# Second attention: even heads' scores one block ahead, value projection beside the scores, output sums taken at the front of a chunk's third block

## The edit

The scores of the two head groups become separate steps. Those of the even heads are computed one block ahead of those of the odd heads. The value projection, formerly four matmuls of 512 columns, is cut into matmuls of 64 columns that stand between the score matmuls and use the other half of the PE's rows. The transposes of the weights now work on 64 rows at a time, which gives the transposed weights another order. On ACT the copy of the transposed weights comes at the end of the block whose transposes it follows, in place of the next block's start; one copy of the next chunk's input moves from DVE to ACT. On POOL a block's division comes in the block itself. On DVE the output sums of the chunk before are taken at the start of the third block, no longer within the second. The orders of the smaller steps follow. The core of the diff:

```diff
-            def scores(c, par, j, first=False):
+            def scores(c, j, h, values=None):
                 n = c * CHUNK_BLOCKS + j
...
-                if not first:
-                    pe.wait_ge(att2_e_ready, n)
+                after(pe, att2_e_ready, 2 * (n - 1) + (h + 1))
                 pe.sem_inc(pe_gate, 1)
+                at = slice(h * SEQ, (h + 1) * SEQ)
                 for half in range(2):
-                    for h in range(2):
-                        at = slice(h * SEQ, (h + 1) * SEQ)
-                        mm(score_heads[h][half * SEQ:(half + 1) * SEQ, :], ident_bf[at, at], mask_bf[at, :],
-                           start=True, stop=False, skip_group_check=True)
+                    mm(score_heads[h][half * SEQ:(half + 1) * SEQ, :], ident_bf[at, at], mask_bf[at, :],
+                       start=True, stop=False, skip_group_check=True)
                 for p in range(PAIRS):
                     for half in range(2):
...
+                        ins = mm(score_heads[h][half * SEQ:(half + 1) * SEQ, p * SEQ:(p + 1) * SEQ],
+                                 qr[par][p][at, toks], kT2[par][at, toks],
+                                 start=False, stop=(p == PAIRS - 1), skip_group_check=True)
+                    if p == PAIRS - 1:
+                        ins.then_inc(att2_s_done, 1)
+                    if values:
+                        value_part(*values, 1 - h, p)
+
+            def value_part(c, j, r, p):
+                at = slice(r * D, (r + 1) * D)
+                for h in range(2):
+                    ins = mm(values_ps[r][h * SEQ:(h + 1) * SEQ, p * D:(p + 1) * D],
+                             vT2[c % 2][at, (2 * j + r) * SEQ:(2 * j + r + 1) * SEQ], wo_w[at, h, p],
+                             start=(p == 0), stop=(p == PAIRS - 1), skip_group_check=True)
...
             def weights_T(c, j, values_ps=values_ps, vw_read=1):
...
-                for half in range(2):
-                    if vw_read:
-                        pe.wait_ge(vw_ready, (n + 1) * 2 + half + 1)
-                    for p in range(half * 4, half * 4 + 4):
-                        ins = nc.tensor.transpose(values_ps[half][:, (p % 4) * P:(p % 4 + 1) * P],
-                                                  p_sc[:, j % 2, p * P:(p + 1) * P], ident[:])
-                    ins.then_inc(pT_done, 1)
+                if vw_read:
+                    pe.wait_ge(vw_ready, (n + 2) * 2)
+                pe.sem_inc(pe_gate, 1)
+                for p in range(PAIRS):
+                    for r in range(2):
+                        at = slice(r * SEQ, (r + 1) * SEQ)
+                        ins = nc.tensor.transpose(values_ps[r][:, p * SEQ:(p + 1) * SEQ],
+                                                  p_sc[at, j % 2, p * P:(p + 1) * P], ident[at, at])
...
             def phase(b, j, par, prev, front, more):        # PE
                 f = b + 1
-                scores(b, par, j, not prev and j == 0)
+                scores_values(b, j, 1, (b, j))
                 if j < 3 and front:
                     queries(f, 1 - par, 2 * j + 2)
+                    q_norms(f, 2 * j + 1)
...
-                value_proj(b, par, j, prev or j >= 2)
...
+                if j < 3 or front:
+                    scores_values(*lag(b, j, -1), 0, (b, j))
...
+                if prev or j >= 1:
+                    weights_T(*lag(b, j, 1))
                 if prev or j >= 2:
                     values_out(*lag(b, j, 2))
...
             def phase(b, j, par, prev, front, more):        # ACT
                 f = b + 1
-                if prev or j >= 2:
-                    copy_pT(*lag(b, j, 2), not prev and j < 4)
...
+                softmax_exp(b, j, 0)
...
+                copy_vw(b, j, 0)
                 if j == 3 and front:
                     copy_kT(f, 1 - par)
-                copy_vw(b, j)
+                softmax_exp(b, j, 1)
+                copy_vw(b, j, 1)
+                if j == 2 and more:
+                    chunk_high(f + 1, par)
                 if j < 3 and front:
                     square(f, 2 * j + 3)
...
+                if prev or j >= 1:
+                    copy_pT(*lag(b, j, 1), not prev and j < 3)
...
             def phase(b, j, par, prev, front, more):        # DVE
                 f = b + 1
-                scores_max(b, j)
+                if j == 2 and prev:
+                    take_out(b - 1)
+                scores_max(b, j, 1)
...
+                if j < 3 or front:
+                    scores_max(*lag(b, j, -1), 0)
...
-                    if prev:
-                        take_out(b - 1)
...
+                softmax_sum(b, j, not prev and j < 2)
```

More of the change, by code:

```diff
@@ L386, in build @@
         gxT_ready = sem("gxT_ready")
+        gxT_high = sem("gxT_high")
         kn_done = sem("kn_done")
@@ L515, in lag @@
         def lag(b, j, back):
-            return (b, j - back) if j >= back else (b - 1, j - back + CHUNK_BLOCKS)
+            return divmod(b * CHUNK_BLOCKS + j - back, CHUNK_BLOCKS)
         def flat(ap):
@@ L810, in heads, with q_root @@
                 return p_sc[:, j % 2].rearrange("p (h s) -> p h s", s=SEQ)
-            def q_root(c, par, steps):
+            def q_root(c, par):
                 pool.wait_ge(q_rms_in, c + 1)
-                for step in steps:
+                for step in range(NEWTON_STEPS):
                     order(pool.tensor_tensor(q_root_t, q_root_y, q_root_y, ALU.mult))
@@ L881, in phase @@
             def phase(b, j):
-                if j == 3 and b + 1 < CHUNKS:
-                    q_root(b + 1, (b + 1) % 2, range(1))
-                exp_bias(b, b % 2, j)
+                exp_bias(b, j, 1)
                 if j == 0 and b > 1:
                     out_norm(b - 2)
+                if j == 2 and b > 0:
+                    out_rows(b - 1)
+                if j == 3 and b + 1 < CHUNKS:
+                    q_root(b + 1, (b + 1) % 2)
+                if b + 1 < CHUNKS or j < 3:
+                    exp_bias(*lag(b, j, -1), 0)
+                if j == 0 and b + 1 < CHUNKS:
+                    key_square(b + 1)
                 if j == 2 and b + 1 < CHUNKS:
                     key_finish(b + 1)
-                if j == 3 and b + 1 < CHUNKS:
-                    q_root(b + 1, (b + 1) % 2, range(1, NEWTON_STEPS))
                 if b == CHUNKS - 1:
@@ L894, in phase @@
                     if j == 3:
+                        gap_power(0)
+                        rows_scale(1)
                         weight_rest(0)
[L896 to L906, removed]
+                        weight_low(0)
+                softmax_divide(b, j)
             key_square(0)
@@ L910, in _ @@
             ln_root(ROT_NORMS)
-            q_root(0, 0, range(NEWTON_STEPS))
+            q_root(0, 0)
+            exp_bias(0, 0, 0)
             for b in range(CHUNKS):
@@ L1268, in _ @@
             pe.wait_ge(moe_w_ready, 1)
-            def scores(c, par, j, first=False):
+            def scores(c, j, h, values=None):
                 n = c * CHUNK_BLOCKS + j
-                if j == 0:
+                par = c % 2
+                if j == 0 and h == 0:
                     pe.wait_ge(kT_ready, c + 1)
                     pe.wait_ge(q_sum_ready, (c + 1) * PAIRS)
-                if not first:
-                    pe.wait_ge(att2_e_ready, n)
+                after(pe, att2_e_ready, 2 * (n - 1) + (h + 1))
@@ L1283, in scores @@
                 for p in range(PAIRS):
                     for half in range(2):
[L1285 to L1290, removed]
@@ L1291, in scores @@
-                ins.then_inc(att2_s_done, 1)
-            def value_proj(c, par, j, free=True):
-                if j == 0:
-                    pe.wait_ge(vT_ready, c + 1)
[L1297 to L1306, removed]
+                        toks = slice((2 * j + half) * SEQ, (2 * j + half + 1) * SEQ)
@@ new lines, in scores @@
+                        ins = mm(score_heads[h][half * SEQ:(half + 1) * SEQ, p * SEQ:(p + 1) * SEQ],
[11 more added lines that the diff above has]
+                             start=(p == 0), stop=(p == PAIRS - 1), skip_group_check=True)
+                if p == PAIRS - 1:
+                    ins.then_inc(vw_done, 1)
@@ L1308, in weights_T, with value_free, scores_values @@
+            def value_free(c, j, r):
+                n = c * CHUNK_BLOCKS + j
+                if j == 0 and r == 0:
+                    pe.wait_ge(vT_ready, c + 1)
+                if n > 1:
+                    pe.wait_ge(pT_ready, (n - 2) * 2 + (r + 1))
+            def scores_values(c, j, h, values):
+                value_free(*values, 1 - h)
+                scores(c, j, h, values)
             def weights_T(c, j, values_ps=values_ps, vw_read=1):
@@ L1399, in phase @@
                 f = b + 1
-                scores(b, par, j, not prev and j == 0)
+                scores_values(b, j, 1, (b, j))
                 if j < 3 and front:
                     queries(f, 1 - par, 2 * j + 2)
+                    q_norms(f, 2 * j + 1)
```

(103 more changed lines are left out.)

36 lines of the change are left out of this document (10 added, 26 removed).

## The computation

```python
def _L1_attn_ref(x, wq, wkv, wo, q_norm_w, k_norm_w):
    q = x @ wq.T
    kv = x @ wkv.T
    k, v = (kv[..., :64], kv[..., 64:])
    ...
    q = _rmsnorm(_rope(q), q_norm_w)
    k = _rmsnorm(_rope(k), k_norm_w)
    ...
    scores = jnp.einsum('bqgtd,bqgsd->bqgts', q, k) * scale
    scores = jnp.where(mask[None, None, None], scores, NEG)
    attn = jax.nn.softmax(scores, axis=-1)
    out = jnp.einsum('bqgts,bqgsd->bqgtd', attn, v)
    out = out.transpose(0, 3, 1, 2, 4).reshape(Bx, Tx, 16 * 64)
    return out @ wo.T
# then h = _layernorm(h + out)
```

## Where the time went without the edit

| what | value |
|---|---|
| time, median of 3 | 2233.86 us (2233.07 to 2235.92) |
| the profiled execution: its time, its span | 2234.25 us, 2232.4 us |
| PE matmul busy | 2109.0 us (94%) |
| DVE busy | 1494.5 us (67%) |
| ACT busy | 1245.9 us (56%) |
| POOL busy | 477.7 us (21%) |
| chain that ended last | PE 70%, POOL 10%, issue 10%, DVE 6%, ACT 4% |

### One profiled run, no edit

One profiled execution on the slowest core, in us unless ns is written; L12 is line 12 of the kernel. 1 busy time (PEld: TensorE's weight loads), 2 busy tenths in 40 slices (PEclk: granted clock), 3 DMA queues, 4 the chain that ended last, 5 costly groups with the idle time before them and its releaser, 6 DMA issues.

```text
span 2232.4 us, 45743 instructions
## 1 busy us (share of the span) xinstructions
PE 2109.0 (94%) x17072; PEld 1593.9 (71%) x17072; DVE 1494.5 (67%) x2529; ACT 1245.9 (56%) x2695; POOL 477.7 (21%) x806
## 2 busy tenths in 40 slices
PE   6999999999999999999999999998899789997797
PEld 4777777787777777778777777775555566665565
DVE  4666676666666667666666666675666668786465
ACT  2555555555555555555555555554665278888665
POOL 3100000100000000010000001003776335555433
PEclk9999999999999999999999999999999789999799
DMA  3000000000000000000000000000000000000000
GB/s 104 4 2 3 4 2 3 2 4 3 2 4 2 4 4 2 3 2 4 3 2 4 2 3 4 1 1 1 1 2 1 1 2 2 2 3 2 2 9 14
DMA packets 58209, 12.17 MB, mean 5 GB/s; under 512 B 55183, under 2 KB 56911, under 8 KB 57807
## 3 DMA queue, kind: packets, MB, share of 16 engines
q1 hardware_dynamic: 58063, 10.15, 2.6%
HBM read 9.09 MB, written 1.05 MB: 5 GB/s over the span
## 4 chain that ended last, share of the span: by engine, by line
PE 70%; POOL 10%; issue 10%; DVE 6%; ACT 4%; SPq 0%; DMA 0%; POOLq 0%; DVEq 0%; ACTq 0%
PE bank L989 21%; PE bank L982 15%; PE bank L984 14%; PE bank L974 7%; PE bank L966 2%; POOL p_sc L839 2%; PE bank L1288 2%; POOL p_sc L751 1%; PE bank L1316 1%; DVE p_max L2390 1%; PE bank L1174 1%; ACT p_sc L1812 1%; DVE p_sum L2395 1%; POOL ln_rstd L733 1%; DVE bank L2418 1%
## 5 line engine op out<-in xcount | busy, mean ns | idle before, releaser
L2034 DVE SCALAR_TENSOR_TENSOR prod_bd<-bank,neg_b,abar 128x450 f32<-128x450 f32 x684 | 468.6, 685 | 441.3 <-PE bank L989 429.3
L1558 ACT ACTIVATE ah_sb<-bank 128x450 f32<-128x450 f32 x684 | 373.8, 546 | 632.3 <-PE bank L984 632.1
L989 PE MATMUL bank<-ah_sb,w_s 128*128 128x450 f32 x1368 | 628.8, 541 | 0.0
L982 PEld LDWEIGHTS bank<-mix,h_sb 128*128 128x128 f32 x2736 | 466.1, 189 | 192.7 <-issue 178.2
L982 PE MATMUL bank<-mix,h_sb 128*128 128x150 f32 x2736 | 581.2, 294 | 0.7 <-ACT h_sb L1554 0.7
L984 PE MATMUL bank<-mix,h_sb 97*128 97x150 f32 x2736 | 574.8, 291 | 0.0
L1554 ACT ACTIVATE h_sb<-bank 128x512 f32<-128x512 f32 (+1 forms) x684 | 406.4, 595 | 65.7 <-PE bank L974 39.4
L984 PEld LDWEIGHTS bank<-mix,h_sb 97*128 97x128 f32 x2736 | 436.5, 190 | 0.0
L974 PE MATMUL bank<-w_hl,y_hl 128*128 128x512 f32 (+1 forms) x684 | 423.8, 620 | 7.2 <-DVE y_hl L2026 7.2
L2043 DVE TENSOR_REDUCE sT<-prod_bd 128x900 f32 (+1 forms) x342 | 372.7, 1090 | 40.6 <-DVE prod_bd L2034 16.2
L599 POOL COPY pT<-p_sc 75x144 f32<-75x144 f32 x172 | 52.0, 330 | 1032.7 <-PE bank L966 1026.7
(11 more groups left out here) (373 smaller groups left out, 2513.2 us busy)
## 6 DMA issues: line engine op xcount, KB each, us to landing
p_sc<-in_x_dram SPq DMA_DIRECT2D x42, 56.2 KB, 2.0
p_sc<-in_x_dram SPq DMA_DIRECT2D x44, 28.1 KB, 2.4
lat_w<-in_lat_w_dram SPq DMA_DIRECT2D x1, 1024.0 KB, 5.1
vw<-in_q_w_dram SPq DMA_DIRECT2D x1, 1024.0 KB, 5.7
out_dram<-hN SPq DMA_DIRECT2D x8, 128.0 KB, 1.9
rows<-in_rows_dram SPq DMA_DIRECT2D x1, 516.0 KB, 3.6
pT<-in_w_blocks_dram SPq DMA_DIRECT2D x1, 512.0 KB
vw<-in_e_w_dram SPq DMA_DIRECT2D x1, 512.0 KB, 5.1
```

What stands on the lines that cost most here:

```text
L982: nc.tensor.matmul(ah_ps[pair][:, at:at + 2 * V], h0_sb[:, k % 2, 0, chans], mix[:, 0], start=(q == 0), stop=False, skip_group_check=True)
L989: nc.tensor.matmul(z_ps[pair][:, 0:PAIR_V], w1_s[:], ah_sb[:, pair, :], start=True, stop=True).then_inc(z_done, 1)
L1558: nc.scalar.activation(ah_sb[:, pair, :], ah_ps[pair][:, 0:PAIR_V], ACT.Copy).then_inc(ah_ready, 1)
L2034: vec.scalar_tensor_tensor(prod[:, k % 2, pair].rearrange("p (j v) -> p j v", v=V), z_ps[pair][:, 0:PAIR_V].rearrange("p (j v) -> p j v", ...
```

## Expected

With the ring through POOL's division cut, PE's own work was to set the pace: -2.8 + 0.6 + 0.4 = -1.8 us per full chunk, seven times -12.6, last chunk -4, extra scores +1, together -16: 2218 us, range 2208 to 2232.

## Timing with the edit

Run time went down by 1.4%.

| what | before | after |
|---|---|---|
| time, median (lowest to highest) | 2234.07 us (2233.07 to 2235.92, 4 runs) | 2204.05 us (2199.65 to 2204.29, 4 runs) |
| ratio, 95% interval | | 0.986 [0.9843, 0.9877] |
| profiled execution: time, span | 2234.25, 2232.4 us | 2199.65, 2197.9 us |
| chain that ended last | PE 70%, POOL 10% | PE 78%, POOL 6% |

The kernel became 30.0 us faster. The profiled execution of the changed kernel is its fastest of four, so the two traces differ by 34.5 us of span, some 4 us more than the medians. Measured again beside the experiments, the kernel before took 2226.3 to 2228.8 us in seven of twenty runs and 2230.8 to 2235.7 us in the others; against the seven the gain would be 22 to 25 us.

The account below looks back on a forecast made before the run.

Parts of the forecast that it names:

- The division is on PE's way, and the change takes it off: Second attention: PE waits for POOL's division before the weights' transposes, 13.8 us in 180 us; the change gives most of a block.
- the ring: Second attention, 9.1 us a block: scores, row maximum, exponentials, sum, division, transposes, next scores follow one another; the change cuts it.
- ACT's 28.4 busy us of 32: Full chunks of the second attention, before the change: exponentials were said to fill ACT to 28.4 of 32 us.
- PE's own work grows by 0.6 us a chunk: PE in each full chunk: its own work sets the pace after the change and adds 0.6 us to the sum.
- nothing for the transposes: Transposes of the weights on PE: same volume in twice as many instructions, counted as zero.
- 0.15 us a block for the masks: Masks on PE: four side by side in 0.24 us become two and two, about +0.15 us a block.
- 2.8 us of waits go, about 0.4 us of small new ones come: PE's waits per full chunk of 37.2 us: 2.8 us vanish, about 0.4 us appear since ACT's load stands near PE's.
- the copy that moved to it: One copy of 0.6 us a chunk moves to ACT, which then stands at 33.4 us near PE's 35 us.
- About 1 us from each block of the last chunk: Last chunk, without query work: the ring alone rules, and four blocks each lose about 1 us, -4 us.
- The 1 us allowed for the extra scores ahead of the first block: Start of the second attention: the extra scores ahead of the first block cost 1 us.
- The strongest other way: Sixteen half-height transposes each pay a full weight load, 2.0 us not 1.02: about 2248 us; chance of slower by over 0.2%: 0.13.

## Afterwards

### Why the prediction missed

The prediction was 2218 us, within 2208 to 2232; measured were 2204.05 us. The direction was right and the gain, 30.0 us against 16, was nearly double.

**The main cause, stated outright.** Before, every block ended in a wait of PE for POOL's division of the softmax weights. In a full chunk the chain of work went around once a block, 9.1 us:

```profile
1911.92 1.92 POOL p_sc L839
...
1913.88 1.09 PE bank L1316 x8
...
1915.31 0.98 PE bank L1288 x64
...
1916.32 1.29 DVE p_max L2390 x2
1917.61 0.61 DVE bank L2418
...
1919.44 1.22 DVE p_sum L2395
...
1921.02 1.91 POOL p_sc L839
```

That is division, transposes, masks and scores, maxima, rotation, sum, division. With the even heads' scores a block early and the sum and division in the block itself, the division is done well ahead of its transposes (at 1895.94 us, the transposes at 1901.69 us). The number that shows it: a delay of 1.23 us put before each division cost the kernel before 44.9 us (39 us is 32 times the delay) and the changed kernel 2.3 us.

**"The division is on PE's way, and the change takes it off": right.** PE waited 13.8 us for it in 180 us before, and not at all after. But the prediction had the exponentials among the steps of the ring, and in the full chunks they weren't: those of the block whose sum starts at 1919.44 us had ended at 1914.63 us. What joined one block's maxima to the other's sum was DVE's list, in which the sum stood behind maxima and rotations. It also read ACT's 28.4 busy us of 32 as exponentials; they are all of ACT's work.

**"PE's own work grows by 0.6 us a chunk": the step that failed.** The prediction said that with the ring cut PE's own work sets the pace, and that held: after the change the chain of a steady lap lies on PE. But it had the size of that work wrong, and its sign. It counted nothing for the transposes and 0.15 us a block for the masks. Masks, scores and value projection now take 2.52 us a block where they took 2.29 us, so 0.23 us more. But the sixteen transposes on 64 rows took 0.64 us instead of 1.02. These two make 0.6 us less a chunk (4 times 0.15). By PE's whole busy time in a steady lap the work fell by 1.0 us, from 34.13 to 33.09, where the sum had it growing by 0.6 us: 1.6 us a chunk. The waits were mis-sized by 0.6 us the other way, see below, so that the lap gave 2.86 us (37.17 to 34.31) against 1.8 predicted, over 7 us in seven chunks. With the eight full transposes put back into the changed kernel the steady lap grew by 1.02 us, all of it PE's busy time: the small transposes are the whole fall. How much of it shows in the time is less sure: the median grew by only 1.7 us, within the spread, the trace, counted from the start of the second attention's stage on, by 6.0 us.

The Trainium skill (TensorEngine Tiling (Array Packing), section "Key Properties") says that different tiles can load weights and multiply in parallel. The traces fit this: two transposes on the two row halves took 80 ns a pair (0.64 us by 8), where one full transpose took 128 ns (1.02 by 8), and the first value matmul started 0.02 us after the masks on the other row half. It didn't make the score steps cheaper: masks, scores and values took 2.52 us a block against 2.29.

**"2.8 us of waits go, about 0.4 us of small new ones come": mis-sized, but not the cause.** PE was idle for 3.0 us of a steady lap before and 1.2 us after, so 1.8 us went and not 2.4. What the remaining waits are for, one of 0.8 us before masks and one of 0.4 us before transposes, the profile doesn't name. ACT is the second full engine; the copy that moved to it, 0.6 us a chunk, found room. The prediction had this right: ACT had 33.4 busy us in a lap of 34.3.

**"About 1 us from each block of the last chunk": too small by half.** That stretch gave 8.5 us, not 4; three blocks of it came 10.9 us apart before and 8.3 us after. There PE has little to do, and ACT went from 23.4 busy us in 32 to 30.2. The prediction looked at this gap of ACT and then took only a part of it. It said that there the ring rules alone, and here the exponentials did belong to it: in the chain of work from 2055 to 2088 us before, they are the largest part, 36.8%, and PE's masks at 2066.49 us had waited 1.91 us for them. After the change the even scores no longer wait for the odd exponentials of the block before. That this gave the 8.5 us, and that nearly full ACT sets the pace there now, is argued from these numbers and wasn't tested apart: the chain of after names no cause for 23% of that window.

**What the prediction left out: the clock.** In the trace before, two laps ran 3.9 and 1.4 us longer than the other four, with a granted clock of 0.89 to 0.92 in windows inside them. After, the two longest exceeded the others by 0.3 and 0.4 us, and the clock was 1.00 from 1820 us to the last chunk: some 4.5 us of the 21.7 that six laps gave. These stretches are partly chance: over twenty later runs the kernel before took 2226.3 to 2235.7 us, its shortest at a mean granted clock of 0.980 and its longest at 0.976. The one trace of it is of a long run (2234.25 us), so where the short ones gained 6 to 8 us is open. The 1 us allowed for the extra scores ahead of the first block doesn't show: the start of the stage took 50.5 us after and 48.0 before, but 46.9 and 47.8 us in two variants of the changed kernel that compute the same extra scores. The Trainium skill (TensorE: Matmul & The Clock Gate, section "What's actually happening") says that the clock is set by how busy TensorE has recently been; these traces go that way in the large, PE being busy 29.0 to 30.7 of 32 us before and 30.4 to 31.6 after in the full chunks, but windows with 29.0 us busy had the full clock too.

**The strongest other way, each of the sixteen transposes paying a full load (2.0 us), didn't occur**: they took 0.64 us.

**The sum over all.** Of the 14 us by which the gain was missed, PE's work and the waits in the laps account for over 7 us and the last chunk for 4.5 us. The rest, some 2 us, isn't placed: the clock and the untouched work, which the prediction left out, each moved by more than that between runs, and what they gave is luck.

**What was tried of the parts alone.** Small transposes alone in the kernel before: 2237.3 us, 0.2% slower. The sum alone earlier: 2251.6 us. Split score steps without the lead: 2290.0 us. None of these is the gain, and in the last one, where the value copies were moved too, all of it is lost. The lead with the sum left late, and the interleaving of the value projection by itself, weren't tried; that the lead and the earlier sum are needed together is therefore argued from the two failures, and not shown.

### What to carry to other kernels

When an engine waits once a round for the end of a chain through other engines, delay that chain on purpose by a known amount: if all of it arrives in the time, the chain sets the pace, and an order that gives it a round of slack can be worth more than cheaper instructions on it, as here (30 us against nothing). Read from the chain which steps are on it: a step may be joined to the next only by its place in an engine's list. Before moving one step earlier in an in-order list, write down what it pushes back; here an earlier sum alone turned one wait into two others. And where such a ring goes, size the gain by the work that the fullest engine still has (PE's 33.1 us in a lap that became 34.3; ACT's 23.4 of 32 us in the last chunk), each engine's new instruction shapes costed one by one. Compare traces from the first touched instruction on: here the untouched work moved by up to 6.7 us from trace to trace.

### What the runs showed of the hardware that wasn't expected

Sixteen fp32 transposes of 64 rows by 128 columns, alternating between the two row halves, took 0.64 us; eight of 128 by 128 took 0.97 to 1.02 us for the same data.

A small saving on PE in front of a wait can be lost to the clock. With small transposes alone, PE busy 28.1 to 29.0 of 32 us, the granted clock fell to 0.95 in every second window (a short stretch at 1.2 GHz, the rest at 2.4) and the laps with such a stretch took 38.2 us instead of 36.76. In the changed kernel, with PE busy 30.4 us or more of 32, it stayed at 1.00 through the full chunks. In the kernel before with the late division, laps at full clock took 42.07 us and others 44.6 to 46.2 us, a window inside the longest showing 0.84. This is seen side by side in three kernels. The busy share of a window alone doesn't tell: windows of the late-division kernel with PE busy 25.6 and 26.4 of 32 us had 1.00. The cause wasn't tested apart.

A POOL copy of 128 by 128 took 0.53 us, between 0.29 us for 64 columns and 0.61 us for 256 of other operations: the time of POOL isn't read off by columns alone.
